# A gated delta-rule layer on one core: engine orders from a list scheduler, and no extra products at the end

## The edit

The hand-set times stay, as priorities. The new `arrange` makes one task for each step and engine, with a fixed duration (`WORK`) and the tasks that it needs (`before`, the text of the waits). It then places tasks on a time line of five engines: always the one that can start first, and of those that can start at the same time the one with the lowest priority value. `URGENT` lowers that value for the recurrence and what feeds it; a change of ScalarE's function table adds `SWITCH` to it. Each engine issues in the order that results. `fill` is taken out, and one wait is added ahead of `mix` on VectorE.

```diff
-FILL_CHUNK = (0.3, 0.6, 1.5, 4.3, 4.6, 5.2, 10.5, 11.5, 12.5, 13.5)
-FILL_TAIL = 24
+URGENT = {"solve": 6.0, "state": 6.0, "read": 6.0, "gpq": 6.0, "decay": 10.0, "scores": 10.0, "logs": 10.0, "cneg": 10.0,
+          "norm2": 5.0, "units": 10.0, "turn": 10.0, "cross1": 10.0, "cross2": 10.0, "blocks": 30.0, "block": 30.0,
+          "invert": 10.0}
+SWITCH = 2.0
...
-    n = 0
-    for c in range(CPB * batches - 8, CPB * batches):
-        for at in FILL_CHUNK:
-            put(PHASE * c + at, "fill", n, 0)
-            n += 1
-    for k in range(FILL_TAIL):
-        put(end + k * 28.0 / FILL_TAIL, "fill", n + k, 0)
     return out
-def program(steps, engine):
-
-    return [st[1:] for st in sorted(steps, key=lambda st: st[0] + LATER.get(st[1], {}).get(engine, 0.0))]
+WORK = {
+    "begin": (("pe", 1.37),),
+    "proj": (("pe", 1.37), ("act", 0.65), ("pool", 1.1)),
...
+    "invert": (("dve", 0.52),),
...
+    "solve": (("pe", 0.66), ("act", 0.3)),
+    "state": (("pe", 1.08), ("dve", 0.45)),
+    "read": (("pool", 0.65), ("pe", 0.66), ("dve", 0.6)),
...
+}
...
+def before(step, engine, earlier):
...
+    if at == ("proj", "act"):
+        of_chunk("pe", "readq", CPB * (s + 1) - RING - 1)
+        if i == NSTEP - 1:
+            need("pe", "vals", s - 2, 0)
...
+    elif at == ("solve", "pe"):
+        need("dve", "read", s, i)
+        of_tile("act", "cross2", chunk // 2)
...
+def arrange(steps):
...
+    urge = {e: {step: nominal[step] + LATER.get(step[0], {}).get(e, 0.0) - URGENT.get(step[0], 0.0) for step in nominal}
+            for e in ENGINES}
+    left = len(tasks)
+    while left:
+        best = None
+        for engine in ENGINES:
+            hold = 0.0
+            if engine == "pe" and len(ring) >= 3:
+                hold = done_at.get((EVACUATE[ring[-3][0]], ring[-3]), 1e9)
+            for step, at in ready[engine].items():
+                t = max(at, free[engine])
+                if engine == "pe" and step[0] in EVACUATE:
+                    t = max(t, hold)
+                cost = urge[engine][step]
+                if engine == "act" and TABLE.get(step[0], table) != table:
+                    cost += SWITCH
+                if best is None or (t, cost) < best[0]:
+                    best = ((t, cost), engine, step)
+        (t, _), engine, step = best
+        assert t < 1e8, (step, engine)
+        del ready[engine][step]
+        end = t + length(engine, step, table)
...
+        free[engine] = end
+        orders[engine].append((t, step))
+        land = end + (LANDING.get(step[0], 0.0) if engine == "sp" else 0.0)
+        done_at[engine, step] = land + HOP
+        left -= 1
+        for key in follow.get((engine, step), ()):
+            missing[key] -= 1
+            start_at[key] = max(start_at.get(key, 0.0), land + (HOP if key[0] != engine or engine == "sp" else 0.0))
+            if missing[key] == 0:
+                ready[key[0]][key[1]] = max(start_at[key], first(*key))
+    return orders
+
+
+def program(orders, engine):
+
+    return [step for _, step in orders[engine]]
...
-    steps = order(NG)
+    steps = arrange(order(NG))
     on_pe = program(steps, "pe")
...
             def mix(s, j):
                 tile = TPG * s + j
                 ps = wait_ring(dve, ("mix", s, j))
+                if tile >= 1:
+                    dve.wait_ge(fin_done, tile)
...
-            def fill(n):
-
-                if n == 0:
-                    pe.wait_ge(silu_done, NSTEP * (NT // TPB))
-                for k in range(4):
-                    mm(proj_bank[n % 2][:, 0:BT], w_taps[:, 0, 0, k, :], x16[:, 0, k:BT + k], start=(k == 0), stop=(k == 3))
-
```

More of the change, by code:

```diff
@@ L213, in order @@
     finish(end + 2, groups - 1, TPG - 1)
-    n = 0
-    for c in range(CPB * batches - 8, CPB * batches):
-        for at in FILL_CHUNK:
-            put(PHASE * c + at, "fill", n, 0)
-            n += 1
-    for k in range(FILL_TAIL):
-        put(end + k * 28.0 / FILL_TAIL, "fill", n + k, 0)
-    return out
-def program(steps, engine):
-    return [st[1:] for st in sorted(steps, key=lambda st: st[0] + LATER.get(st[1], {}).get(engine, 0.0))]
+    return out
+WORK = {
+    "begin": (("pe", 1.37),),
+    "proj": (("pe", 1.37), ("act", 0.65), ("pool", 1.1)),
+    "norm2": (("pe", 1.1),),
+    "logs": (("pe", 0.0), ("dve", 0.2), ("act", 0.7)),
+    "cneg": (("dve", 0.2),),
+    "cum": (("pool", 0.9), ("pe", 0.8), ("act", 0.6), ("dve", 0.3)),
+    "decay": (("pool", 2.1), ("pe", 0.5), ("dve", 0.7), ("act", 0.8)),
+    "scores": (("pe", 1.1), ("dve", 0.85), ("sp", 1.9)),
+    "units": (("sp", 2.4),),
+    "invert": (("dve", 0.52),),
+    "blocks": (("sp", 3.9),),
+    "block": (("sp", 1.9),),
+    "turn": (("dve", 0.9),),
+    "cross1": (("pe", 0.7), ("act", 0.75)),
+    "cross2": (("pe", 0.7), ("act", 0.75)),
+    "keys": (("pe", 0.6), ("dve", 0.7)),
+    "vals": (("pe", 0.65), ("dve", 0.7)),
+    "gate": (("pe", 0.85), ("act", 0.65), ("pool", 1.3)),
+    "solve": (("pe", 0.66), ("act", 0.3)),
+    "state": (("pe", 1.08), ("dve", 0.45)),
+    "read": (("pool", 0.65), ("pe", 0.66), ("dve", 0.6)),
+    "readq": (("pe", 0.66),),
+    "gpq": (("dve", 0.3),),
+    "outs": (("pe", 0.66),),
+    "o": (("dve", 0.3),),
+    "rms": (("sp", 0.45), ("dve", 1.3)),
+    "gated": (("act", 0.55), ("dve", 0.9)),
+    "turn_o": (("pe", 0.4), ("act", 0.4)),
+    "mix": (("pe", 0.7), ("dve", 0.8)),
+    "ln1": (("act", 0.55), ("dve", 0.35)),
+    "split": (("pe", 0.27), ("act", 0.3), ("dve", 0.3)),
+    "up": (("pe", 0.6), ("act", 0.62), ("dve", 0.7)),
+    "mid": (("pe", 1.9), ("act", 0.62), ("dve", 0.7)),
+    "down": (("pe", 0.6), ("dve", 0.85)),
+    "ln2": (("act", 0.55), ("dve", 0.35), ("sp", 0.45)),
+}
@@ new lines @@
+APART = {("decay", "pool"), ("read", "pool"), ("rms", "sp")}
+TABLE = {"proj": "silu", "gate": "silu", "logs": "exp", "cum": "exp", "decay": "exp", "gated": "exp", "ln1": "exp",
+         "ln2": "exp"}
+LOAD = 1.28
+LANDING = {"scores": 2.2, "units": 4.0, "blocks": 3.2, "block": 2.4, "rms": 2.2}
+EVACUATE = {"gate": "act", "vals": "dve", "decay": "dve", "scores": "dve", "keys": "dve", "cross1": "act",
+            "cross2": "act", "turn_o": "act", "mix": "dve", "split": "dve", "up": "dve", "mid": "dve", "down": "dve"}
@@ new lines, with need, of_tile, of_chunk @@
+ENGINES = ("pe", "dve", "act", "pool", "sp")
+FIRST = 26.0
+WEIGHTS = 66.0
+HOP = 0.15
+def before(step, engine, earlier):
+    name, s, i = step
+    chunk = CPG * s + i
+    tile = TPG * s + i
+    out = []
+    def need(eng, name, s, i):
+        if s >= 0 and i >= 0:
+            out.append((eng, (name, s, i)))
+    def of_tile(eng, name, t):
+        if t >= 0:
+            need(eng, name, t // TPG, t % TPG)
+    def of_chunk(eng, name, c):
+        if c >= 0:
+            need(eng, name, c // CPG, c % CPG)
+    at = (name, engine)
+    if name in ("begin", "proj", "norm2", "logs") and step in earlier:
+        for eng, other in earlier[step].get(engine, ()):
+            need(eng, *other)
+    if at == ("proj", "act"):
+        of_chunk("pe", "readq", CPB * (s + 1) - RING - 1)
+        if i == NSTEP - 1:
+            need("pe", "vals", s - 2, 0)
+    elif at == ("norm2", "pe"):
+        need("pool", "proj", s, 2 * i)
+        need("pool", "proj", s, 2 * i + 1)
+    elif at == ("logs", "act"):
+        need("dve", "vals", s - 2, 0)
+        of_tile("dve", "rms", TPB * (s - 4) + 1)
+    elif at == ("cneg", "dve"):
+        need("act", "logs", s, 0)
+        need("dve", "cum", 0, 0)
+        of_tile("pool", "decay", TPB * (s - 2) + 1)
+    elif at == ("decay", "pool"):
+        need("dve", "cneg", tile // TPB, 0)
+        of_tile("dve", "decay", tile - 1)
+        of_tile("act", "decay", tile - 2)
+        of_chunk("dve", "scores", 2 * (tile - 2) + 1)
+    elif at == ("decay", "pe"):
+        need("pool", "decay", s, i)
+    elif at == ("scores", "pe"):
+        need("pe", "logs", chunk // CPB, 0)
+    elif at == ("scores", "dve"):
+        tile = chunk // 2
+        of_tile("act", "decay", tile)
+        if tile >= TPG:
+            of_chunk("sp", "scores", 2 * (tile - TPG) + 1)
+        of_tile("pe", "cross1", tile - TPG)
+        of_chunk("pe", "outs", 2 * (tile - SLOTS) + 1)
+    elif at == ("scores", "sp"):
+        need("dve", "scores", s, i - 1)
+    elif at == ("units", "sp"):
+        of_chunk("sp", "scores", 2 * (TPB * s + i) + 1)
+        need("sp", "blocks", s - 1, 0)
+    elif at == ("invert", "dve"):
+        need("dve", "invert", s, i - 1) if i > 1 else None
+        if i == 1:
+            need("sp", "units", s, 0)
+            need("sp", "units", s, 1)
+    elif at == ("blocks", "sp"):
+        need("dve", "invert", s, B - 2)
+        of_tile("sp", "block", TPB * (s - 2) + 1)
+    elif at == ("block", "sp"):
+        need("sp", "blocks", tile // TPB, 0)
+        need("pool", "cum", 0, 0)
+        of_chunk("pe", "solve", 2 * (tile - TPG) + 1)
+    elif at == ("turn", "dve"):
+        need("sp", "block", s, i)
+        of_tile("act", "cross1", tile - 1)
```

(183 more changed lines are left out.)

## What the kernel has to compute

```python
# x: 1 x 2048 x 128, 8 heads, key size 128, value size 32, float32
beta  = 2 * sigmoid(x @ Wb);  alpha = exp(-exp(A_log) * softplus(x @ Wa + dt_bias))
q, k  = l2norm(silu(conv4(x @ Wq))), l2norm(silu(conv4(x @ Wk)))   # causal, 4 taps, per channel
v     = silu(conv4(x @ Wv))
for t in range(T):                                    # state: heads x 32 x 128
    retained = state @ k_t
    state = a_t * (state - b_t * outer(retained, k_t)) + b_t * outer(v_t, k_t)
    o_t = state @ q_t
out = o * rsqrt(mean(o*o) + 1e-5) * o_norm_w * silu(x @ Wg)
x1 = layernorm(x + out @ Wo)
h = relu(s0 * ([x1, -x1] @ sign(k0))) * 2;  h = relu(s1 * (h @ sign(k1))) * 2
result = layernorm(x1 + s2 * (h @ sign(k2)))
```

## Baseline

| | before |
|---|---|
| median of 3 runs | 671.23 us |
| the profiled execution's own time | 670.13 us |
| its span in the trace | 668.1 us |
| TensorE (PE) busy | 583.3 us, 87% |
| VectorE (DVE) busy | 394.6 us, 59% |
| ScalarE (ACT) busy | 312.0 us, 47% |
| GpSimd (POOL) busy | 152.1 us, 23% |
| mean granted TensorE clock | 0.962 |

### One profiled run, no edit

How to read it: one execution, slowest core, us unless ns; L and a number is a source line. 1 busy time by engine, 2 the same in 40 slices (tenths; PEclk the granted TensorE clock), 3 DMA queues, 4 the chain that set the end, 5 groups by cost and what they waited for, 6 DMA issues and landing times.

```text
span 668.1 us, 21611 instructions
## 1 busy us (share of the span) xinstructions
PE 583.3 (87%) x9190; PEld 492.4 (74%) x9190; DVE 394.6 (59%) x1153; ACT 312.0 (47%) x538; POOL 152.1 (23%) x169
## 2 busy tenths in 40 slices
PE   4689899939898989898889989998999679989997
PEld 3567688837787878777778867876788567778886
DVE  0798127815854695457655764668457855754442
ACT  3344533423365655456255545647365534335343
POOL 1077723401141223021412041213121301001000
PEclk9999799968999999999899979999999998899999
DMA  5820020040023002300130013100310131020000
GB/s 170 240 54 1 2 56 11 8 78 18 2 36 71 2 10 33 73 2 10 21 67 22 11 18 55 37 1 20 62 35 3 21 61 34 10 33 11 10 6 8
DMA packets 83024, 23.77 MB, mean 36 GB/s; under 512 B 72048, under 2 KB 79472, under 8 KB 82928
## 3 DMA queue, kind: packets, MB, share of 16 engines
q1 hardware_dynamic: 82928, 22.40, 15.7%
HBM read 17.14 MB, written 5.24 MB: 33 GB/s over the span
## 4 chain that ended last, share of the span: by engine, by line
PE 56%; DVE 24%; issue 9%; ACT 5%; SPq 2%; POOL 2%; DMA 1%; DVEq 0%; ACTq 0%; POOLq 0%
PE bank L1233 16%; PE bank L1258 5%; DVE prod L1022 5%; PE bank L1423 4%; PE bank L1268 4%; PE recur_ps L1371 3%; DVE xinv L1025 3%; PE bank L1303 3%; PE recur_ps L1359 2%; DVE dec L922 2%; PE bank L1304 2%; DVE h L1148 2%; PE bank L1330 2%; PE bank L1294 2%; PE recur_ps L1381 1%
## 5 line engine op out<-in xcount | busy, mean ns | idle before, releaser
L1233 PE MATMUL bank<-x,w_taps 128*128 128x256 f16 x1728 | 218.7, 280 | 9.4 <-DVE w_taps L930 5.9
L1233 PEld LDWEIGHTS bank<-x,w_taps 128*128 128x128 f16 x1728 | 164.3, 100 | 39.9 <-issue 7.7
L646 POOL TENSOR_TENSOR sq<-kq 128x512 f32<-128x512 f32 x64 | 68.4, 1070 | 321.7 <-ACT kq L745 303.9
L1025 DVE TENSOR_TENSOR xinv<-xinv,prod 128x30 f32<-128x30 f32 (+7 forms) x240 | 76.5, 319 | 8.3
L1022 DVE TENSOR_TENSOR prod<-xinv,unit 128x30 f32<-128x30 f32 (+7 forms) x240 | 70.8, 295 | 3.4
L745 ACT ACTIVATE kq<-bank 128x512 f32<-128x512 f32 x64 | 37.9, 595 | 57.5 <-PE bank L1233 57.2
L1258 PE MATMUL bank<-x,w_taps 128*128 128x256 f16 x416 | 55.3, 282 | 0.0
L745 ACT ACT_TABLE_LOAD x38 | 48.8, 1283 | 0.7
L1258 PEld LDWEIGHTS bank<-x,w_taps 128*128 128x128 f16 x416 | 39.1, 100 | 6.5
L1303 PE MATMUL bank<-kq 128*64 128x64 f32 x512 | 35.1, 233 | 8.7 <-DVE h L1148 8.7
L1001 DVE SCALAR_TENSOR_TENSOR nmat<-bank,dec 128x256 f32<-128x256 f32 x32 | 13.6, 424 | 48.0 <-PE bank L1304 44.7
(11 more groups left out here) (150 smaller groups left out, 933.3 us busy)
## 6 DMA issues: line engine op xcount, KB each, us to landing
unit<-scratch SPq DMA_DIRECT2D x32, 128.0 KB, 2.8
kq<-in_L_attn_conv_k SPq DMA_DIRECT2D x8, 256.0 KB, 10.1
kq<-in_L_attn_conv_q SPq DMA_DIRECT2D x8, 256.0 KB, 10.1
scratch<-nmat SPq DMA_DIRECT2D x64, 32.0 KB, 1.7
xinv<-scratch SPq DMA_DIRECT2D x32, 64.0 KB, 2.4
scratch<-xinv SPq DMA_DIRECT2D x32, 64.0 KB, 2.7
umat<-scratch SPq DMA_DIRECT2D x64, 32.0 KB, 2.0
nmat<-in_L_attn_x SPq DMA_DIRECT2D x4, 256.0 KB, 3.9
```

Source lines behind the costliest of these rows:

```text
L646: nc.gpsimd.tensor_tensor(sq[:, pos % 2, :].rearrange("p (n t) -> p n t", t=2 * C), src, src, ALU.mult).then_inc(sq_done, 1)
L1025: vec.tensor_tensor(xinv[:, 0:rows, i + 1:B], xinv[:, 0:rows, i + 1:B], cut, ALU.add).then_inc(inv_step, 1)
L1233: last = mm(proj_bank[proj_use[b, pos] % 2][:, slot * BT:(slot + 1) * BT], w_taps[:, 2 * pos + slot, w_part, j, :], x16[:, x_part, b * BT ...
```

## Expected

The prediction took TensorE to bound the kernel for most of its length, with hand-set chunk periods and extra products setting the last 168 us. It summed 671 - 36 (end) - 17 (gaps) = 618 us, range 594 to 650 us.

## Measured

Run time went down by 5.6%.

The changed kernel takes 635.75 us (median of 4 runs, 630.11 to 642.19) against 670.92 us before (median of 4 runs); the ratio is 0.944, with a 95% interval of 0.9354 to 0.9526. Ratios and their intervals leave out runs more than 1.5% above the fastest of the same kernel, and medians hold all runs. The profiled execution took 630.11 us, with a span of 628.4 us and a mean granted clock of 0.909 (before: 0.962).

A forecast was written before the change was run, and what follows sets the result against it.

The forecast's parts named there:

- The gaps between 30 and 500 us: TensorE's 49 us idle between 30 and 500 us: an order from measured durations closes about a third, -17 us.
- Projections move earlier: Projections run earlier, up to what the ring of 16 chunks allows; shifts work between stretches, adds no gain.
- The last 168 us: From 500 us on: without extra products and with steps placed as early as possible, same work in 132 us, -36 us.
- the extra products' 5% on the chain of waits: In the stretch from 500 us: extra products hold 5% of the span on the chain that ended last, about 33 us.
- The way to the other side: At the end, real work mostly at the lower clock, the new order stalling: about 690 us; chance of slower 0.07.

## Afterwards

### Why the prediction was right in its total and wrong in its split

The forecast was 618 us, from 671 - 36 - 17, with a range of 594 to 650; the kernel took 635.75 us, so it came out faster, inside the range, with two thirds of the forecast gain (35 of 53 us).

**The main cause of the measured gain is the new order of the steps, in the part of the kernel that never had extra products.** Chunks 2 to 24 of the recurrence took 383 us in both profiled executions with the old order, and 347 us in the changed kernel's (353 to 356 us in three more of the same kernel). Two pairs of runs bound it: with the extra products kept in, the new order took 648.49 us against 672.33 us, and with them out of both kernels 637.23 us against 679.37 us. So the order is worth 24 or 42 us, by what it stands beside.

- *The gaps between 30 and 500 us: a third of 49 us idle closed, 17 us.* The mechanism was right, and the size somewhat low: 24 us, where only the order was changed. Between 30 and 500 us 16.7 us of idle time closed, as forecast (TensorE busy for 437.4 instead of 420.7 us). But that window ends at different work: at 500 us the new order had finished chunk 24, the old one chunk 21. Up to the end of chunk 24 TensorE was idle for 70.2 us before and 47.8 us after, so 22.4 us closed (43 to 49 us idle in five more profiled executions with this order, 71.5 us in the old order without the extra products). The four waits that closed, in front of `turn_o`, `scores`, `split` and `cross2`, went from 27.7 to 1.5 us; a new one of 13.7 us arose in front of `state`. That the closing of these waits carries the gain is read from the traces; no run undid them one by one.
- *Projections move earlier; "that shifts work between the stretches, but adds none".* This step failed. 162 more products ran by the end of chunk 1, and that stretch got no longer (153 us for 155): the work fell into holes there (25.1 us idle for 32.0, which is 6.9 of the 22.4 us) and was gone from the chunks that followed. In chunks 2 to 24 15.5 us were idle time closed and 20.5 us less busy time. Not all of the latter is gain: by the kernel before's busy time per product, an estimate of 13 us of it ran ahead of chunk 1's end, and some 6 us (64 products of `scores`, four of `decay`) were put off behind chunk 24.
- *The last 168 us: the same work in 132 us without the extra products, 36 us.* This term failed. From the end of chunk 21, at 494 us in the kernel before, to the end it took 174 us before and 169 to 173 us in three executions of the changed kernel: 1 to 5 us less, not 36. The forecast kept TensorE's other products at their old length. Behind chunk 24 they took 94.7 us, and 60.2 us before (115.5 us busy less 55.3 us of extra products), with the clock at 0.70 instead of 0.95 in the last eight chunks; some 6 us of the difference are the products put off. Taken out of the old order alone, the removal made the kernel slower, 679.37 against 671.4 us (ratio 1.0111, 1.0076 to 1.0146): the clock went from 0.95 to 0.63, and the other products were busy for 38 us longer (566.1 us, against 528.0 in the kernel before, its 583.3 less 55.3). So the extra products' 5% on the chain of waits (about 33 us) was no saving to be had.
- *The way to the other side: the real work at the end falls to the lower clock and eats up the gain, 690 us.* The mechanism came about: 0.70 and 0.56 of the full clock behind chunk 24. It ate up most of the end's term, but not the order's; so 690 us was far off.
- *What the low clock costs.* With extra products only in TensorE's gaps, the new order took 628.04 us against 637.23 us for the changed kernel, measured on another chip (ratios to the kernel before: 0.9339, 0.9304 to 0.9374, and 0.9457, 0.937 to 0.9543). That is about 9 us. Even so the part from the end of chunk 21 on took 161 us, 12 us less than before, so the estimate of 132 us for the last 168 was also too short by itself; it had no row behind it. What bounds that part at the higher clock was not tried.

So the total was near in part by luck, since two errors stood against each other: the order's gain was set at 17 us where it is 24 or 42, and the gain from the removal was set at 36 us where it is, by the order around it, a loss of 8 us or a gain of about 11 us. The gain of 11 us is 648.49 - 637.23 on two chips; by the stretches behind chunk 24 it is 5 to 8 us, and the ratio with the products in (0.9609, 0.955 to 0.9668) overlaps with one of the four ratios of the changed kernel (0.9527, 0.9455 to 0.9599) and not with the others.

The urgency of the recurrence isn't what made chunks 2 to 24 shorter: with the priorities for it and the price of a table change taken out, they took 346 us. Placing each step where it can start is enough there. Fewer changes of ScalarE's function table aren't the cause either: that kernel has 114 of them, as many as the kernel before, and the changed kernel 109.

### What to carry to other kernels

In a kernel whose busiest engine issues in order, look for that engine's waits group by group (who ended the idle time ahead of each product): an engine at 90% can hold several places where one step was put too early, and everything behind it stands still. Measure progress by the work (the end of chunk 24), not by idle time in a fixed window, and look at what was put off behind the mark, for that is no gain. Products that nobody reads are not simply waste on the chain: before counting them as a saving, ask what the clock does without them, and if they are to stay, try them only where the engine would be idle: here that took 628.04 us, against 637.23 us without them and 648.49 us with all of them at their old places.

### What the runs showed of the hardware

- One wait of 7 us on TensorE preceded the fall of the clock in the changed kernel: behind it 32 products of `mid` took 3.57 us, and 1.95 us when 52 unread products filled the hole. The page "TensorE: Matmul & The Clock Gate" of the Trainium skill, in its section on HAM oscillation, tells of the same pattern, waits between bursts that send the clock down; this trace agrees, with a wait for VectorE in place of the page's wait for a DMA.
- In the old order the clock fell behind chunk 24 without so long a wait. TensorE's waits just ahead were 1.45, 1.58 and 0.94 us, and the 16 `solve` products behind them, at 551 us, took 1.07 us (0.66 us at the full clock), in the kernel before as in the one without extra products. The first extra product comes only then, at 551.74 us; with them the clock stood at 1.00 from 560 to 570 us, and without them at 0.50.
- In the changed kernel the clock did not come back for good: from chunk 24 to chunk 32 it was 0.70 on average, though TensorE was busy for 80.65 of 100 us there, while the stretch before ran at 0.97 with 324.3 of 347 us.
- The sixteen runs of the changed kernel, with the low clock in it, lay between 629.44 and 643.07 us; the four runs with the gaps filled lay between 626.34 and 630.66 us. What sets this spread was not tried.
